# Four graph attention layers on 3125 nodes: where the edge attributes of the third layer are multiplied and summed

## The chip, the core and the metric

The kernel runs on one core of one Trainium2 chip (trn2). The metric is the device time of one execution in microseconds, as the median of three runs.

## What is computed

The graph has 3125 nodes with 256 numbers each and 50,000 edges, sorted by destination. Four layers follow one another, each behind a layer norm and a relu, each added to x. The second and the fourth layer have two rounds of attention, so there are six in all. Only the third layer (the fourth round) uses the edge attributes, 64 numbers an edge, in its logits. Cut to what matters here:

```python
def _L2_gnn_ref(h, w, snorm_n, edge_src, edge_dst, W_self, W_func, W_att):
    h_s = h @ W_self.T
    z = h @ W_func.T
    concat_z = jnp.concatenate([z[edge_src], z[edge_dst], w], axis=-1)
    e = jax.nn.leaky_relu(concat_z @ W_att.T, negative_slope=NEG_SLOPE)[:, 0]
    m = jax.ops.segment_max(e, edge_dst, num_segments=N)
    e_exp = jnp.exp(e - m[edge_dst])
    alpha = e_exp / jax.ops.segment_sum(e_exp, edge_dst, num_segments=N)[edge_dst]
    agg = jax.ops.segment_sum(alpha[:, None] * z[edge_src], edge_dst, num_segments=N)
```

The part of W_att that meets w is a vector of 64 numbers. The product of w with it, one number an edge, is called the edge term here; it depends on inputs only.

## The kernel before

The program is a string of stages, and each ends before the next begins: the preparation (prepare), then in turn seven node phases (node_phase, n = 0 to 6) and six edge passes (edge_pass, n = 0 to 5). The "third pass" is edge_pass with n = 2 and the "fourth" is n = 3, the only one whose layer has edge_term=True.

**The walk.** Edges are taken in tiles of 128, and two tiles make a unit. A table made in the preparation lists 220 units in the order in which the passes walk over them (a unit that spans two blocks of destinations stands in it twice). Eight tiles make a group, so a pass has 55 groups. The tables of the walk (src_of, dst_in_block, ends_here, edge_term) have an edge of the tile on each of 128 partitions and a column for each of 440 steps.

**The preparation.** VectorE counts where each unit stands (lines 276 to 289). GpSimd gathers the units' sources and destinations by that index (line 262). ScalarE's queue writes the destinations to DRAM in the order of the walk (lines 234 to 236) and reads them back shifted by one edge (line 240), and VectorE compares them (lines 307 and 308) to find where segments start and end. TensorE turns the tables (line 367) and VectorE copies them out of PSUM (line 336). The edge term is made here as well: SyncE loads the edge attributes in four chunks of 98 edges a partition (line 218), VectorE multiplies each by the weights att_e (line 296) and sums over the 64 (line 298). The result goes to DRAM (line 221), GpSimd gathers it in the order of the walk (line 267), and TensorE turns it with the other tables. On VectorE's queue the four chunks stand between line 289 and line 301.

**A pass.** Every engine runs the same slots, one for each group. GpSimd only issues gathers of source rows, eight in a slot (line 993), into a ring of four groups. SyncE loads penalties (line 973, called pens) and the bytes of the one-hot matrices (line 977), double-buffered. VectorE finds the maxima of the group's logits: tile_maxima (scans, lines 1033 to 1037), tile_chain (lines 1046 and 1049, which TensorE waits for), group_maxima (lines 1057 to 1062, which wait for TensorE's answer) and exponents (lines 1069 to 1086). In between it adds finished sums to acc (line 1115) and rescales (line 1105). In some passes it also multiplies some of the messages (line 1095), by weights that lie in PSUM; in the third pass all messages are ScalarE's (line 1296). TensorE transposes the source logits (line 1177), sums the messages of the group before last (line 1217, four matmuls in each of four places of a slot), and between these answers VectorE's steps. What each engine waits for is in semaphores; the order in each slot is written out by hand in the functions named slot.

**A node phase** takes 25 blocks of 128 nodes through load, norm, transpose (line 859) and projection (line 872), and stores x, h and the table of rows that the next pass gathers. GpSimd makes the inverse deviations (lines 787 and 789) that VectorE's line 562 waits for. VectorE's weights() (lines 545 and 549) waits for the weights' loads.

Of the kernel before, what the change touches and what calls it, by code (L numbers as in the profile page):

```python
# [107 lines left out]
MAX_RING = 4  # L108

# [39 lines left out]
def prepare(nc, ctx, st, io, sb):  # L149
# [3 lines left out]
    with ExitStack() as c:  # L153
# [3 lines left out]
        def sem(name):  # L157
# [8 lines left out]
        unit_i = tmp("unit_i", [P, WALK_ROWS], I32)  # L166
# [6 lines left out]
        ea_rows = tmp("ea_rows", [P, WALK_ROWS, UE])  # L173
# [11 lines left out]
        att_e = tmp("att_e", [P, EDGE_DIM])  # L185
        EPP = UNITS * UNIT
        NCH = 4
        CH = -(-EPP // NCH)
        ea_in = tmp("ea_in", [P, 2, CH * EDGE_DIM])
        ea_out = tmp("ea_out", [P, EPP])  # L190
        psum = [c.enter_context(nc.psum_tensor(f"turn{k}", [P, 512], F32)) for k in range(5)]

        s_in, s_att, s_t, s_b, s_ea_st, s_seq, s_sh, s_bi = (sem(n) for n in (
            "prep_in", "att_in", "unit_index", "block_store", "ea_store", "walk_dst_store", "shifted", "block_row"))
        s_eain = [sem("ea_in0"), sem("ea_in1")]
        s_g = [sem("src_got"), sem("dst_got"), sem("ea_got")]
        s_eadone, s_walk, s_mark, s_pen, s_turned, s_dve, s_link, s_chain, s_goes = (sem(n) for n in (
            "ea_chunk_done", "walk_f_ready", "marks_ready", "pen_store", "tables_turned", "prep_done",
# [4 lines left out]
        def _(sp):  # L203
# [8 lines left out]
            sp.dma_start(att_e[:, :], io["att"][2 * DIM:2 * DIM + EDGE_DIM].partition_broadcast(P)).then_inc(s_att, 16)  # L212
# [45 lines left out]
        def _(pool):  # L258
# [6 lines left out]
            pool.wait_ge(s_ea_st, 16)  # L265
            for k in range(WALK_ROWS):
                nc.gpsimd.indirect_dma_start(
                    out=ea_rows[:, k, :], out_offset=None, in_=io["ea_units"][:, :],
                    in_offset=bass.IndirectOffsetOnAxis(ap=unit_i[:, k:k + 1], axis=0)).then_inc(s_g[2], 16)

        @blk.vector
        def _(dve):
# [77 lines left out]
            dve.wait_ge(s_turned, 6)  # L350
            v.tensor_copy(sb["goes_on"][:, :], psum[0][:, 0:GROUPS])
            v.drain().then_inc(s_dve, 1)

        @blk.tensor
        def _(pe):
            pe.wait_ge(s_in, 128)
            for n, rows in enumerate((src_f, dst_f, ends, starts, ea_rows)):
# [4 lines left out]
                if n == 4:  # L362
                    pe.wait_ge(s_g[2], 16 * WALK_ROWS)
# [1087 lines left out]
```

## Time and profile before

| what | value |
|---|---|
| median of 3 runs | 4329.18 us (4327.34 to 4339.91) |
| the profiled execution's own time | 4343.25 us |
| its span in the profile | 4341.5 us |
| busy in the span | PE (TensorE) 3484.2 us (80%), DVE (VectorE) 2829.3 (65%), ACT (ScalarE) 2534.0 (58%), POOL (GpSimd) 2629.4 (61%) |
| mean granted clock of TensorE | 0.815 of full speed |
| traffic | 650.25 MB, mean 150 GB/s |

The span is one execution, from the first instruction to the last. PE and PEld are TensorE's matmuls and its loads of weights, SPq and ACTq are DMA issues by SyncE and ScalarE. "Busy" counts neither semaphore waits nor the issue of a DMA by SyncE or ScalarE. Where a row has [1.25 <-DMA ...], the engine had been idle for 1.25 us and what is named ended the wait. The shares are averages over stages with different limits.

### The profile page before, as it was taken

How to read it: one execution, taken by the hardware profiler on the slowest of the kernel's cores; microseconds unless marked ns; L12 is line 12 of the kernel's file. 1: busy time of each engine (PE TensorE's matmuls, PEld its weight loads, DVE VectorE, ACT ScalarE, POOL GpSimd, SP SyncE). 2: the span in 40 equal slices, each digit the busy share in tenths (PEclk: the TensorE clock that was granted, in tenths of full speed). 3: DMA queues.
4: the chain of work that ended last, by engine and by line, in shares of the span. 5: the costliest groups of instructions: out<-in, count | busy, mean ns of one | idle time of the engine just before them, and what ended most of it. 6: DMA issues, size and time to landing. Idle time of an engine off the chain costs nothing. (4 is left out here: it accounts for less than half of the span.)

```text
span 4341.5 us, 78141 instructions
## 1 busy us (share of the span) xinstructions
PE 3484.2 (80%) x15162; PEld 2494.2 (57%) x15163; DVE 2829.3 (65%) x9332; ACT 2534.0 (58%) x7613; POOL 2629.4 (61%) x2900
## 2 busy tenths in 40 slices
PE   0458989668999986889876989865999995689994
PEld 0236666436777765666654666643777774456663
DVE  7867777777888874444444455566778788454445
ACT  0147777438999974555534555533788872355552
POOL 0267777347777715777735777734777760577772
PEclk9977777778999996776787677777999998677766
DMA  4754444347777723444455444446777763444444
GB/s 169 218 149 127 128 128 128 90 148 223 218 218 218 219 81 105 120 119 120 120 134 145 118 120 119 119 118 198 223 221 221 220 193 84 107 120 120 119 119 130
DMA packets 330843, 650.25 MB, mean 150 GB/s; under 512 B 70969, under 2 KB 199322, under 8 KB 330202
## 3 DMA queue, kind: packets, MB, share of 16 engines
q0 software_dynamic: 155168, 467.51, 39.2%
q1 hardware_dynamic: 165344, 172.72, 13.4%
q10 hardware_dynamic: 10202, 8.69, 0.6%
q14 instruction: 96, 0.79, 0.1%
q8 instruction: 33, 0.54, 0.1%
HBM read 590.86 MB, written 57.78 MB: 149 GB/s over the span
## 5 line engine op out<-in xcount | busy, mean ns | idle before, releaser
L993 POOL DMA_INDIRECT e_rows<-dram_rows_table,src_of x2640 | 2499.0, 947 | 1158.4 <-issue 721.3
L1217 PE MATMUL e_ps_sum<-e_rows,e_onehot 128*128 128x260 f32 (+3 forms) x7040 | 2290.1, 468 | 44.2 <-DVE acc L1115 34.4
L1217 PEld LDWEIGHTS e_ps_sum<-e_rows,e_onehot 128*128 128x128 f32 x7040 | 1473.1, 226 | 326.5 <-issue 66.6
L1296 ACT ACTIVATE e_rows<-e_rows 128x64 f32<-128x64 f32 (+3 forms) x5500 | 1611.2, 378 | 0.2
L1264 ACT ACTIVATE e_onehot_T<-onehot_nodes 128x1024 bf16 (+1 forms) x330 | 348.0, 1054 | 1018.3 <-PE e_ps_logits L1187 965.7
L1115 DVE TENSOR_TENSOR acc<-acc,e_ps_sum 128x520 f32 (+3 forms) x1320 | 672.2, 509 | 268.4 <-PE e_ps_sum L1217 127.0
L1033 DVE TENSOR_TENSOR_SCAN e_ps_logits<-e_pens,e_ps_logits 8x128 f32<-8x128 bf16 (+2 forms) x330 | 138.0, 418 | 442.0 <-PE e_ps_logits L1177 439.7
L1303 ACT ACTIVATE e_onehot<-e_bytes_in 128x1024 f32<-128x1024 uint8 x330 | 345.4, 1047 | 44.3 <-PE e_ps_sum L1217 44.3
L1095 DVE TENSOR_TENSOR e_rows<-e_rows,e_ps_weights 128x512 f32<-128x512 f32 (+1 forms) x660 | 343.6, 556 | 0.0
L872 PE MATMUL n_ps_proj<-n_wx,n_hT 128*128 128x258 f32 (+5 forms) x1100 | 329.8, 445 | 0.0
L859 PE MATMUL n_ps_hT<-ident,n_h 128*128 128x128 f32 x400 | 85.2, 320 | 277.5 <-DVE n_h L562 210.2
L787 POOL TENSOR_TENSOR n_small<-n_small,eps 128x1 f32<-128x1 f32 x125 | 35.0, 280 | 390.8 <-DVE n_small L556 286.5
L821 ACT ACTIVATE n_hT<-n_ps_hT 128x256 f32<-128x256 f32 (+1 forms) x150 | 67.8, 452 | 346.4 <-PE n_ps_hT L859 345.6
L872 PEld LDWEIGHTS n_ps_proj<-n_wx,n_hT 128*128 128x128 f32 x1100 | 215.5, 216 | 80.9 <-issue 61.2
L1238 PEld LDWEIGHTS e_ps_chain<-e_links,spread 1*128 1x128 f32 (+2 forms) x660 | 108.6, 205 | 247.2 <-DVE e_links L1049 222.5
L859 PEld LDWEIGHTS n_ps_hT<-ident,n_h 128*128 128x128 f32 x400 | 48.0, 156 | 322.7 <-DVE n_h L562 209.0
L1238 PE MATMUL e_ps_chain<-e_links,spread 1*128 1x16 f32 (+2 forms) x660 | 141.5, 288 | 110.7 <-DVE e_links L1049 110.6
L1105 DVE TENSOR_TENSOR acc<-acc,e_ps_rho 128x256 f32 (+1 forms) x330 | 168.4, 510 | 80.9 <-DVE acc L1115 64.7
L1232 PEld LDWEIGHTS e_ps_chain<-e_ends,pick 8*128 8x128 f32 (+2 forms) x660 | 117.8, 222 | 176.3 <-DVE e_ends L1037 111.2
L1187 PE MATMUL e_ps_logits<-e_er_parts,e_onehot_T 128*128 x2640 | 160.2, 173 | 71.7 <-DVEq L1011 44.4
L1247 PEld LDWEIGHTS e_ps_chain<-ident,e_links 1*128 1x128 f32 (+2 forms) x660 | 117.9, 222 | 163.6 <-issue 82.3
L1187 PEld LDWEIGHTS e_ps_logits<-e_er_parts,e_onehot_T 128*128 128x128 bf16 x2640 | 122.7, 100 | 103.8 <-issue 85.2
(162 smaller groups left out, 3429.7 us busy)
## 6 DMA issues: line engine op xcount, KB each, us to landing
e_rows<-dram_rows_table,src_of POOLq DMA_INDIRECT x2640
e_bytes_in<-dram_onehot SPq DMA_DIRECT2D x330, 128.0 KB
e_pens<-dram_pen SPq DMA_DIRECT2D x1265, 8.0 KB
n_dst_bcast<-dram_dst_local SPq DMA_DIRECT2D x55, 256.0 KB, 3.9
ea_in<-in_edge_attr SPq DMA_DIRECT2D x4, 3136.0 KB, 10.9
dram_rows_table<-n_tb SPq DMA_DIRECT2D x75, 128.5 KB, 2.8
dram_x_mid<-n_x_out SPq DMA_DIRECT2D x75, 128.0 KB, 2.3
n_in_x<-dram_x_mid SPq DMA_DIRECT2D x75, 128.0 KB, 2.6
```

What stands on the lines that cost most here:

```text
L872: mm = nc.tensor.matmul(psum_f[t.b % 2][:, at:at + hi - lo], hT[:, t.b, k * P:(k + 1) * P], wx[:, k, lo:hi], start=(k == 0), stop=(k == L. ...
L993: nc.gpsimd.indirect_dma_start(out=rows[r][:, s, 0:L.row], out_offset=None, in_=io[f"rows{n}"][:, :], in_offset=bass.IndirectOffsetOnAxis( ...
L1033: v.tensor_tensor_scan(ps_el, pens[0:R8, p, 0, :], ps_el, LOW, ALU.add, ALU.max)
L1095: v.tensor_tensor(per_head(R[:, s, 0:F], H), per_head(R[:, s, 0:F], H), ps_weights[:, s:R8:GROUP].unsqueeze(2).to_broadcast([P, H, D]), AL ...
L1105: v.tensor_tensor(per_head(A[:, 0:F], H), per_head(A[:, 0:F], H), rho.unsqueeze(2).to_broadcast([P, H, D]), ALU.mult)
L1115: v.tensor_tensor(A, A, S, ALU.add).then_inc(st["added"].sem, 1)
L1187: mm = nc.tensor.matmul(ps_er[:, s, :, :].rearrange("p h c -> p (h c)"), onehot_T[:, s, :], er_parts[:, bass.ds(blocks[s // UNIT] * H, H), ...
L1217: mm = nc.tensor.matmul(ps_sum[k % sum_bufs][:, 512 * h:512 * h + HALF], onehot[:, q, s, :], rows[r][:, s, HALF * h:HALF * (h + 1)], start ...
L1238: nc.tensor.matmul(ps_links_all, sb["spread"][0:H, :], links[0:H, 0:20].rearrange("p (d s) -> p d s", d=2)[:, :, 0:GROUP], start=True, sto ...
L1264: nc.scalar.activation(onehot_T[:, :, :].rearrange("p s e -> p (s e)"), sb["onehot_T"][:, bass.ds(g * GE, GE)], ACT.Copy).then_inc(st["tur ...
L1296: m = nc.scalar.activation(R[:, s, h * D:(h + 1) * D], R[:, s, h * D:(h + 1) * D], ACT.Copy, scale=R[:, s, F + h:F + h + 1])
L1303: nc.scalar.activation(onehot[:, q, :, :].rearrange("p s d -> p (s d)"), bytes_in[:, q, :], ACT.Copy).then_inc(st["onehot"].sem, 1)
```

## The change

The chunks in the preparation go. In the third pass each slot now loads eight edges a partition (128x512 numbers, 256 KB), multiplies them by the weights, which ScalarE has copied into a part of a PSUM bank once, and sums them into eight columns of edge_term. The node phase behind it stores these 392 columns to DRAM, gathers them in the order of the walk, turns them on TensorE and writes edge_term again. The host pads the attributes to 440 edges a partition. The index unit_i is kept for that.

```diff
+EDGE_TERM_PASS = 2
@@ prepare
-        unit_i = tmp("unit_i", [P, WALK_ROWS], I32)
+        unit_i = sb["unit_i"]
...
-            for n in range(NCH):
-                w = min(CH, EPP - n * CH)
-                if n >= 2:
-                    sp.wait_ge(s_eadone, n - 1)
-                sp.dma_start(ea_in[:, n % 2, 0:w * EDGE_DIM],
-                             io["edge_attr"][:, n * CH * EDGE_DIM:(n * CH + w) * EDGE_DIM]).then_inc(s_eain[n % 2], 16)
-            sp.wait_ge(s_eadone, NCH)
-            sp.dma_start(io["ea_flat"][:, :], ea_out[:, :]).then_inc(s_ea_st, 16)
...
-            pool.wait_ge(s_ea_st, 16)
-            for k in range(WALK_ROWS):
-                nc.gpsimd.indirect_dma_start(
-                    out=ea_rows[:, k, :], out_offset=None, in_=io["ea_units"][:, :],
...
-            dve.wait_ge(s_att, 16)
-            for n in range(NCH):
-                w = min(CH, EPP - n * CH)
-                dve.wait_ge(s_eain[n % 2], 16 * (n // 2 + 1))
-                view = ea_in[:, n % 2, 0:w * EDGE_DIM].rearrange("p (j d) -> p j d", d=EDGE_DIM)
-                v.tensor_tensor(view, view, att_e[:, :].unsqueeze(1).to_broadcast([P, w, EDGE_DIM]), ALU.mult)
-                v.drain()
-                v.tensor_reduce(ea_out[:, n * CH:n * CH + w], view, AX_X, ALU.add).then_inc(s_eadone, 1)
@@ node_phase
+            if n == EDGE_TERM_PASS + 1:
+                sp.dma_start(io["ea_flat"][:, :], sb["edge_term"][:, 0:UNITS * UNIT]).then_inc(st["ea_store"].sem, 16)
             slots_of_nodes(slot, sp, n)
@@ VectorE
             slots_of_nodes(slot, dve, n)
+            if n == EDGE_TERM_PASS + 1:
+                dve.wait_ge(*st["ea_turned"].at(1))
+                by_half = psum_t[0][:, :].rearrange("p (j u) -> p j u", j=UNIT)
+                for j in range(UNIT):
+                    v.tensor_copy(sb["edge_term"][:, j:STEPS:UNIT], by_half[:, j, 0:WALK])
@@ GpSimd, ahead of its slots
+                if n == EDGE_TERM_PASS + 1:
+                    pool.wait_ge(*st["ea_store"].at(16))
+                    for k in range(WALK_ROWS):
+                        nc.gpsimd.indirect_dma_start(
+                            out=ea_rows[:, k, :], out_offset=None, in_=io["ea_units"][:, :],
+                            in_offset=bass.IndirectOffsetOnAxis(ap=sb["unit_i"][:, k:k + 1], axis=0)).then_inc(
+                                st["ea_got"].sem, 16)
@@ TensorE, behind its slots
+                if n == EDGE_TERM_PASS + 1:
+                    pe.wait_ge(*st["ea_got"].at(16 * WALK_ROWS))
+                    pe.wait_ge(*st["hT_sb"].at(BLOCKS))
+                    for k in range(WALK_ROWS):
+                        for j in range(UNIT):
+                            at = (j * WALK_ROWS + k) * P
+                            mm = nc.tensor.transpose(psum_t[0][:, at:at + P], ea_rows[:, k, j * P:(j + 1) * P],
+                                                     sb["ident"][:, :])
+                    mm.then_inc(st["ea_turned"].sem, 1)
@@ edge_pass
+        ps_weights, ps_att = ps_weights_all[:, 0:R8], ps_weights_all[:, 128:128 + EDGE_DIM]
@@ SyncE's slot, ahead of the penalties
+                if n == EDGE_TERM_PASS:
+                    if not c.at_least(1):
+                        sp.dma_start(att_e[:, :], io["att"][2 * DIM:2 * DIM + EDGE_DIM].partition_broadcast(P)).then_inc(
+                            st["att_in"].sem, 16)
+                    sp.wait_ge(*st["ea_used"].at(g - 1))
+                    wide_group = GROUP * EDGE_DIM
+                    sp.dma_start(ea_in[:, p, :], io["edge_attr"][:, bass.ds(g * wide_group, wide_group)]).then_inc(
+                        st[f"ea_in{p}"].sem, 16)
@@ VectorE
+            def edge_products(c):
+                if not c.at_least(1):
+                    dve.wait_ge(*st["att_ps"].at(1))
+                dve.wait_ge(*st[f"ea_in{c.p}"].at(16 * (c.half + 1)))
+                view = ea_in[:, c.p, :].rearrange("p (j d) -> p j d", d=EDGE_DIM)
+                v.tensor_tensor(view, view, ps_att.unsqueeze(1).to_broadcast([P, GROUP, EDGE_DIM]), ALU.mult)
+                v.drain()
+                v.tensor_reduce(sb["edge_term"][:, bass.ds(c.no * GROUP, GROUP)], view, AX_X, ALU.add).then_inc(
+                    st["ea_used"].sem, 1)
@@ VectorE's slot
                     tile_chain(c)
+                if c.within(0) and n == EDGE_TERM_PASS:
+                    edge_products(c)
                 if at_work:
                     messages(u, r, 0, 4)
                 if c.within(0):
                     group_maxima(c)
@@ ScalarE, ahead of its slots
+            if n == EDGE_TERM_PASS:
+                act.wait_ge(*st["att_in"].at(16))
+                nc.scalar.activation(ps_att, att_e[:, :], ACT.Copy).then_inc(st["att_ps"].sem, 1)
```

Lines of the new file are shifted against the old one by up to 26. On VectorE in the third pass, one slot from the scans that feed TensorE to the exponents read so before:

```order
L1046 SCALAR_TENSOR_TENSOR e_links<-chain_pen,e_ps_chain 1x8
L1049 ISA
L1049 SCALAR_TENSOR_TENSOR e_links<-chain_pen,e_links,e_ps_chain 1x9
L1057 TENSOR_REDUCE e_bound<-e_ps_chain 8x2
L1059 SCALAR_TENSOR_TENSOR e_seg<-e_pens,e_bound,e_seg 8x128
L1062 SCALAR_TENSOR_TENSOR e_top<-e_pens,e_bound,e_seg 8x128
```

And with the change:

```order
L1064 SCALAR_TENSOR_TENSOR e_links<-chain_pen,e_ps_chain 1x8
L1067 ISA
L1067 SCALAR_TENSOR_TENSOR e_links<-chain_pen,e_links,e_ps_chain 1x9
L1015 TENSOR_TENSOR e_ea_in<-e_ea_in,e_ps_weights 128x512
L1017 ISA
L1017 TENSOR_REDUCE edge_term<-e_ea_in 128x8
L1075 TENSOR_REDUCE e_bound<-e_ps_chain 8x2
L1077 SCALAR_TENSOR_TENSOR e_seg<-e_pens,e_bound,e_seg 8x128
L1080 SCALAR_TENSOR_TENSOR e_top<-e_pens,e_bound,e_seg 8x128
```

The product and the sum now stand between the scan and the reduce that waits for TensorE. On SyncE a slot of the third pass read so before:

```order
L971 REGISTER_ALU
L973 ISA
L973 DMA e_pens<-dram_pen 8x512
L977 ISA
L977 DMA e_bytes_in<-dram_onehot 128x1024
```

And with the change:

```order
L976 ISA
L976 DMA e_ea_in<-in_edge_attr 128x512
L978 REGISTER_ALU
L980 ISA
L980 DMA e_pens<-dram_pen 8x512
L984 ISA
L984 DMA e_bytes_in<-dram_onehot 128x1024
```

The load of attributes, with its wait (ISA) for the products of two slots before, has come ahead of the penalties.

## Rows read from the trace of the kernel before

**Rows 1.** Busy us of each engine (x instructions) in a stretch, granted TensorE clock, DMA share, GB/s
```profile
249.00:820.00 571.00, 495.95 (x1972) 345.06 (x1972) 400.79 (x1487) 413.12 (x1594) 414.00 (x437) 0.74 0.46 123
...
967.00:1581.00 614.00, 569.79 (x2852) 431.31 (x2852) 515.10 (x1434) 553.81 (x2033) 412.56 (x437) 0.97 0.73 208
...
1655.00:2227.00 572.00, 491.05 (x1976) 341.16 (x1974) 275.69 (x1158) 302.50 (x659) 414.66 (x439) 0.71 0.43 115
2227.00:2313.00 86.00, 55.77 (x258) 42.31 (x258) 39.47 (x117) 26.66 (x102) 22.92 (x52) 0.90 0.74 202
```

**Rows 2.** GpSimd's gathers of the third pass: ns min/median/max, first and last start
```profile
L993 POOL DMA_INDIRECT e_rows<-dram_rows_table,src_of x439: 942/946/1056, 1654.4 to 2202.1; - x147
```

**Rows 3.** Timeline of the preparation: start us, us, engine, line, [idle before <-releaser]
```profile
16.82 0.95 POOL L262 DMA_INDIRECT dst_rows<-in_dst_units,unit_i  x1 [0.30 <-issue]
17.49 6.69 DVE L296 TENSOR_TENSOR ea_in<-ea_in,att_e 128x6272 f32<-128x6272 f32 x1 [4.47 <-DMA ea_in<-in_edge_attr]
...
29.19 0.39 ACTq L234 DMA_DIRECT2D dram_walk_rows<-dst_rows  x1
...
33.30 0.39 ACTq L240 DMA_DIRECT2D dst_before<-dram_walk_rows  x1
...
72.53 0.69 DVE L307 TENSOR_TENSOR starts<-dst_rows,dst_before 128x512 f32<-128x512 int32 x1
...
86.06 0.88 DVE L340 MEMSET chain_pen<- 8x990 bf16 x1 [4.32 <-DMA chain_rows<-dram_chain]
```

**Rows 4.** DMA issues of 17.5 to 70.9 us, last number us to landing; then ea_rows
```profile
dst_after<-dram_walk_rows ACTq DMA_DIRECT2D x1, 256.0 KB, 8.3
...
dst_rows<-in_dst_units,unit_i POOLq DMA_INDIRECT x1, 11.5
...
DMA to landing us min/median/max: 2.8/3.1/3.4
```

**Rows 5.** VectorE's groups by shape, whole span: busy us, mean ns
```profile
L1095 DVE TENSOR_TENSOR e_rows<-e_rows,e_ps_weights 128x512 f32<-128x512 f32 x385 | 245.0, 667 | 0.0
...
L549 DVE TENSOR_REDUCE n_wx<-n_wtmp 128x8 f32<-128x512 f32 x4 | 2.5, 678 | 0.1
```

**Rows 6.** Idle of VectorE before line 1057, third pass: us, times
```profile
  PE e_ps_chain L1241: 56.6, 55
```

**Rows 7.** Timeline of the third pass, a slow slot and a fast one
```profile
1904.71 0.38 PE L1177 MATMUL e_ps_logits<-ident,e_rows 128*8 128x128 f32 x1 [0.33 <-DMA e_rows<-dram_rows_table,src_of]
...
1910.92 0.16 DVE L1057 TENSOR_REDUCE e_bound<-e_ps_chain 8x2 f32<-8x16 f32 x1 [1.92 <-PE e_ps_chain L1241]
...
1916.15 0.42 PE L1177 MATMUL e_ps_logits<-ident,e_rows 128*8 128x128 f32 x1
...
1935.01 0.38 PE L1177 MATMUL e_ps_logits<-ident,e_rows 128*8 128x128 f32 x1
...
1939.73 0.16 DVE L1057 TENSOR_REDUCE e_bound<-e_ps_chain 8x2 f32<-8x16 f32 x1 [0.71 <-PE e_ps_chain L1241]
...
1944.77 0.38 PE L1177 MATMUL e_ps_logits<-ident,e_rows 128*8 128x128 f32 x1 [1.25 <-DMA e_rows<-dram_rows_table,src_of]
```

**Rows 8.** First pass: products in a slot (timeline), idle of VectorE before line 1057
```profile
442.31 1.05 DVE L1095 TENSOR_TENSOR e_rows<-e_rows,e_ps_weights 128x256 f32<-128x256 f32 x3
...
  PE e_ps_chain L1241: 5.3, 11
```

**Rows 9.** Timeline of the node phase behind the third pass, its start and its end
```profile
2231.84 1.43 DVE L545 TENSOR_TENSOR n_wtmp<-n_wx,n_avec 128x256 f32<-128x256 f32 x4 [3.47 <-DMA n_avec<-in_a]
...
2236.03 0.38 DVE L562 TENSOR_SCALAR n_h<-n_x_out,n_small 128x256 f32<-128x256 f32 x1
...
2301.44 3.63 PE L872 MATMUL n_ps_proj<-n_wx,n_hT 128*128 128x258 f32 x16
...
2310.85 1.01 POOL L993 DMA_INDIRECT e_rows<-dram_rows_table,src_of  x1 [11.02 <-POOLq L432]
```

**Rows 10.** Timeline of the preparation, GpSimd's first gather of ea_rows
```profile
73.18 1.46 POOL L267 DMA_INDIRECT ea_rows<-dram_ea_flat,unit_i  x1 [55.42 <-DMA dram_ea_flat<-ea_out]
```

More of the change, by code:

```diff
@@ L172, in prepare @@
         dst_after = tmp("dst_after", [P, WALK_ROWS, UE], I32)
-        ea_rows = tmp("ea_rows", [P, WALK_ROWS, UE])
         src_f = tmp("src_f", [P, WALK_ROWS, UE])
@@ L184, in prepare @@
         first_row = tmp("first_row", [P, P])
[L185 to L198, printed above, removed]
+        psum = [c.enter_context(nc.psum_tensor(f"turn{k}", [P, 512], F32)) for k in range(4)]
+        s_in, s_t, s_b, s_seq, s_sh, s_bi = (sem(n) for n in (
+            "prep_in", "unit_index", "block_store", "walk_dst_store", "shifted", "block_row"))
+        s_g = [sem("src_got"), sem("dst_got")]
+        s_walk, s_mark, s_pen, s_turned, s_dve, s_link, s_chain, s_goes = (sem(n) for n in (
+            "walk_f_ready", "marks_ready", "pen_store", "tables_turned", "prep_done",
             "chain_store", "chain_rows_in", "goes_ready"))
@@ L264, in _ @@
                         in_offset=bass.IndirectOffsetOnAxis(ap=unit_i[:, k:k + 1], axis=0)).then_inc(s, 16)
-            pool.wait_ge(s_ea_st, 16)
-            for k in range(WALK_ROWS):
-                nc.gpsimd.indirect_dma_start(
-                    out=ea_rows[:, k, :], out_offset=None, in_=io["ea_units"][:, :],
-                    in_offset=bass.IndirectOffsetOnAxis(ap=unit_i[:, k:k + 1], axis=0)).then_inc(s_g[2], 16)
         @blk.vector
@@ L327, in _ @@
             v.drain().then_inc(s_mark, 1)
-            for n, dst in enumerate((sb["src_of"], sb["dst_in_block"], sb["ends_here"], None, sb["edge_term"])):
+            for n, dst in enumerate((sb["src_of"], sb["dst_in_block"], sb["ends_here"], None)):
                 dve.wait_ge(s_turned, n + 1)
@@ L349, in _ @@
             v.drain().then_inc(s_goes, 1)
-            dve.wait_ge(s_turned, 6)
+            dve.wait_ge(s_turned, 5)
             v.tensor_copy(sb["goes_on"][:, :], psum[0][:, 0:GROUPS])
@@ L356, in _ @@
             pe.wait_ge(s_in, 128)
-            for n, rows in enumerate((src_f, dst_f, ends, starts, ea_rows)):
+            for n, rows in enumerate((src_f, dst_f, ends, starts)):
                 if n == 0:
@@ L361, in _ @@
                     pe.wait_ge(s_mark, 1)
-                if n == 4:
-                    pe.wait_ge(s_g[2], 16 * WALK_ROWS)
                 for k in range(WALK_ROWS):
@@ L456, in node_phase @@
             tb = tmp("tb", [P, R, L.row + L.extra])
+        if n == EDGE_TERM_PASS + 1:
+            ea_rows = tmp("ea_rows", [P, WALK_ROWS, UE])
         if n == 0:
@@ L877, in _ @@
                 slots_of_nodes(slot, pe, n)
+                if n == EDGE_TERM_PASS + 1:
+                    pe.wait_ge(*st["ea_got"].at(16 * WALK_ROWS))
[6 more added lines that the diff above has]
+                    mm.then_inc(st["ea_turned"].sem, 1)
     if L:
@@ L933, in edge_pass @@
         drop = tmp("drop", [P, 2, H])
+        if n == EDGE_TERM_PASS:
+            att_e = tmp("att_e", [P, EDGE_DIM])
+            ea_in = tmp("ea_in", [P, 2, GROUP * EDGE_DIM])
         ps_logits = c.enter_context(nc.psum_tensor(f"e{n}_ps_logits", [P, 512], F32))
-        ps_weights = c.enter_context(nc.psum_tensor(f"e{n}_ps_weights", [P, 512], F32))[:, 0:R8]
+        ps_weights_all = c.enter_context(nc.psum_tensor(f"e{n}_ps_weights", [P, 512], F32))
+        ps_weights, ps_att = ps_weights_all[:, 0:R8], ps_weights_all[:, 128:128 + EDGE_DIM]
         ps_sum = [c.enter_context(nc.psum_tensor(f"e{n}_ps_sum{b}", [P, 2048 // sum_bufs], F32))
@@ L1000, in _ @@
             v = nc.vector
+            def edge_products(c):
[4 more added lines that the diff above has]
+                v.tensor_tensor(view, view, ps_att.unsqueeze(1).to_broadcast([P, GROUP, EDGE_DIM]), ALU.mult)
+                v.drain()
+                v.tensor_reduce(sb["edge_term"][:, bass.ds(c.no * GROUP, GROUP)], view, AX_X, ALU.add).then_inc(
+                    st["ea_used"].sem, 1)
             def split_er():
@@ L1308, in slot @@
                     turned(g + 2)
+            if n == EDGE_TERM_PASS:
+                act.wait_ge(*st["att_in"].at(16))
+                nc.scalar.activation(ps_att, att_e[:, :], ACT.Copy).then_inc(st["att_ps"].sem, 1)
             slots_of_pass(slot, act, ring)
@@ L1339 @@
     "rows0", "rows1", "rows2", "rows3", "message_act", "gathering",
+    "att_in", "att_ps", "ea_in0", "ea_in1", "ea_used", "ea_store", "ea_got", "ea_turned",
 ]
@@ L1351, in build @@
             "src_of": keep("src_of", [P, STEPS], I32),
+            "unit_i": keep("unit_i", [P, WALK_ROWS], I32),
             "dst_in_block": keep("dst_in_block", [P, STEPS]),
@@ L1419 @@
         "dst_last": dst.reshape(UNITS, UE)[:UNITS - 1, UE - 1],
-        "edge_attr": pad(x["edge_attr_64"], EP, 0).reshape(P, UNITS * UNIT * EDGE_DIM),
+        "edge_attr": np.pad(pad(x["edge_attr_64"], EP, 0).reshape(P, UNITS * UNIT * EDGE_DIM),
+                            ((0, 0), (0, (STEPS - UNITS * UNIT) * EDGE_DIM))),
         "iota": np.arange(512, dtype=np.float32),
```

1 line of the change is left out of this document (removed).

## The prediction

> **What bounds the kernel now.** I read the busy time of each stretch first, because the program is a string of stages (preparation, seven node phases, six edge passes) and what a microsecond is worth depends on the stage. The reader is to see in [rows 1] that the first pass (249 to 820 us) and the third (1655 to 2227 us), whose VectorE work differs by 125 us (400.79 against 275.69), take the same 571 to 572 us. What they share is GpSimd at 414 us. The gathers show why: 439 of the third pass's 440 are recorded, the first issued at 1654.4 and the last at 2202.1 us [rows 2]. That is 547.7 / 439 = 1.248 us for each (0.946 us of operation and 0.30 us to the next), so 9.98 us for a slot of eight. **The third pass is paced by the issue of its gathers**, and VectorE is busy for under half of it.
>
> The preparation is different. The timeline of its start [rows 3] shows VectorE alone at work from 17.49 us on: eight operations of 6.69 us, four products and four sums. The next thing on the path, the comparison at line 307, starts at 72.53 us although its inputs were issued at 33.30 us. So here VectorE bounds, and what it does before line 307 is paid in full unless something else is late.
>
> **Part 1, what leaves the preparation.** Eight operations by 6.69 us are 53.5 us, and there are 4.5 us of waiting for their input ahead of the first. They don't all come back, because line 307 then waits for something else: the round trip of the destinations through DRAM. Its steps are in [rows 3, 4]. The last gather of destinations is issued at 16.82 us. Today it lands 11.5 us later, but 3.1 MB loads of edge attributes share the engines; the same form of gather without them (ea_rows, at 73 us) landed 2.8 to 3.4 us after its issue. I take 3.2, so 20.0 us. ScalarE's queue needed 4.1 us from storing the rows (29.19) to loading them shifted (33.30): 24.1 us. The shifted loads, 256 KB each, took up to 8.3 us to land, again beside an attribute load; the 4.1 us just named hold the landing of a store of that size and 1.7 us of issues ahead of the last, so 2.4 to 4.1 us bound an undisturbed one. I take 3.4 for the two loads, since nothing else of size is left in the queues: 27.5 us. **Line 307 starts 72.5 - 27.5 = 45.0 us earlier.** The ends: if the first loads of the kernel also land sooner and every landing is at its best, 50 us; if the shifted loads keep their 8.3 us, 40 us. The Trainium skill (SBUF — State Buffer, "The DMA setup-cost knee") says that a transfer costs about 2 us whatever its size, plus its bytes over 436 GB/s. By that rule the two loads would take an estimated 3.2 us and this part would save 45.2 us, where the row of 8.3 us would leave it at 40.1; no row here has two such loads undisturbed. Behind line 307 nothing is won: VectorE goes on to wait 4.32 us, until 86.06, for the chain rows [rows 3]. The two copies of edge_term, which go, stand ahead of that wait, and the rows don't depend on them. Taken at 0.
>
> **Part 2, what the third pass gets.** VectorE's listing shows where: between line 1067 (the scan that feeds TensorE) and the reduce of e_bound. Each of 55 slots gets a product of 128x512 with the weights read from PSUM, and a sum of 512 to 8. The nearest rows [rows 5] are 0.667 us (a 128x512 product with a PSUM operand) and 0.678 us (the reduction of the same size). With the drain between them and the overlap behind it this is 1.35 us a slot, 74 us in the pass. They stand in the place where VectorE waits for TensorE anyway: 56.6 us over 55 slots, 1.03 us a slot [rows 6]. TensorE has two kinds of slot, as its granted clock goes between 1.2 and 2.4 GHz (0.71 of full speed on average, [rows 1]). A slow one takes 11.44 us from one transpose of source logits to the next and VectorE waits 1.92 us in it, so the new work hides completely [rows 7]. A fast one takes 9.76 us, of which 1.25 us are a wait for gathered rows, so 8.51 us of TensorE's own, and VectorE waits 0.71 us; there 1.35 - 0.71 = 0.64 us would show on TensorE's chain: 9.15 us, still under the 9.98 us of the gathers. The first pass is the proof at hand [rows 8]: it has three products of 0.4 us, 1.05 us together, in the same place, its waits there are only 5.3 us over 11 slots, and it takes 571 us. So I take **0 us for the slots** and 0.4 us for the last one, behind which no gather runs (1.35 - 1.03, rounded up). SyncE's listing shows one load of 256 KB more a slot, 14.4 MB, ahead of the load of penalties. It is issued two slots ahead of its use. The pass goes from 115 to about 140 GB/s; the second pass moves 208 GB/s [rows 1] and its GpSimd time, 412.56 us for 437 operations, is no longer. Cost 0. ScalarE's copy of the weights into PSUM and its wait for a 32 KB load stand at the pass's start, under the first slot's eight gathers (10 us): 0.
>
> **Part 3, what the node phase behind it gets.** SyncE issues a 200 KB store first, so every load behind it is 0.3 to 0.4 us later, and the weights that VectorE waits for at 2231.84 us [rows 9] stand behind 200 KB more. The two gathers wait on GpSimd ahead of its norms: 3 us for the store's landing and 3 for two gathers put the first norm at about 2232 us, and VectorE wants it at 2236.03 us, behind the weights; hidden, with 4 us to spare. At the end TensorE's four transposes and VectorE's two copies (2 us by estimate: a transpose is no longer than a fast matmul, a copy of 220 shorter than the 512 of [rows 5]) follow the last projections, which end at 2305.1 us, while the last stores hold the next pass's first gather until 2310.85; hidden. The phase moves 202 GB/s with the DMA engines 74% busy [rows 1], so 0.46 MB more are at most 2.3 us. Ends 0 and 2.4; I take **1.5 us**, the late weights plus a little traffic.
>
> **The sum.** -45.0 + 0.4 + 1.5 = **-43 us** against the profiled execution, 4343.3 us, which gives 4300. That execution is 14 us above the median of the runs, 4329.2 us, so the median of the changed kernel should be 4329 - 43 = **4286 us**, 1.0% faster. About 0.3% (13 us) is what a measurement of this kernel can tell from no change.
>
> **Rivals.**
> - **The round trip was slow by itself (0.06).** If the gather's 11.5 us and the loads' 8.3 us are not the attributes' fault, line 307 starts at 28.3 + 4.1 + 8.3 = 40.7 us and only 32 us are saved: 4299. For it: these are the only landings of those very transfers. Against it: the undisturbed rows of like size [rows 4].
> - **TensorE's chain becomes the bound of the third pass (0.10).** Half slots of 11.44 and half of 9.15 us are 10.30 on average, 0.32 over the gathers' pace: 55 x 0.32 = 18 us back, 4304. For it: today the two kinds average 9.98, exactly the pace. Against it: the first pass, and that the share of slow slots is not fixed; a TensorE that falls behind stops waiting for rows.
> - **The clock stays at 1.2 GHz in the third pass (0.04), the case on the other side.** TensorE now waits for VectorE in its fast slots and looks idler there. If the granted clock then stayed low, every slot would be 11.44 us: 55 x 1.46 = 80 us more, 4366, slower. It costs all that was won once slots average 0.78 us over the pace (70% of them slow), and shows as slower from 81%. Against it: at the low level TensorE has no idle time of its own left, and the first pass holds 0.74 with VectorE fuller [rows 1]. The Trainium skill (TensorE: Matmul & The Clock Gate, "HAM oscillation — how this bites in real kernels") says that idle stretches between bursts of matmuls drop the clock to half and that the loss comes from that; the trace agrees as far as the third pass has 0.71 where the fuller second has 0.97.
> - **VectorE's new work holds up the gathers (0.02).** One gather in the preparation took 1.46 us instead of about 1.0 beside a product of two SBUF tensors [rows 10]. If each slot's gathers lost all of 1.35 us: 74 us, 4360. Against it: in the first pass 275 products with a PSUM operand leave them at 0.946 us, and the longest of the third pass is 1.056.
>
> **How the numbers follow.** My forecast has 0.78. Its own range is 4276 to 4296 (40 to 50 us saved, the phase's 0 to 2.4 us, some us between runs). The range 4276 to 4306 adds the first two rivals and leaves out the slower ones and stray runs. Faster by over 0.3%: 0.93 (forecast and the first two). Within 0.3%: 0.02 (a partial clock loss). Slower: 0.05 (the rest of the last two).
>
> **What would show it.** Right: the comparison of line 307 (278 in the new file) starts at about 27.5 us; the third pass's gathers still span 548 us; the new product takes 0.67 us and the sum 0.68; the wait before e_bound falls from 56.6 to under 10 us; the granted clock of the pass stays within 0.70 to 0.76; the node phase behind is 1 to 2 us longer. Wrong: a gap between gathers that TensorE ends, a granted clock under 0.65, or the shifted rows landing after 35 us.

## The result, and the profile after

The changed kernel takes **4297.7 us** (median of 4 runs, 4294.8 to 4300.9), against 4329.6 for the kernel before (4 runs): a ratio of 0.992, 95% interval 0.990 to 0.994. That is faster, 32 us by the medians, and 12 us slower than the predicted 4286: inside the full range of 4276 to 4306, but outside the 4276 to 4296 that the forecast gave for its own mechanism. A repetition on another chip (*change_again*, below) saved 28.7 us. One run in this document, of the kernel *moved*, fell in a slower state (4658.8 us at a granted clock of 0.62) and is left out; with it the median of *moved* would be 4289.5 us and not 4287.6. The profiled execution took 4300.9 us with a span of 4299.1, so it is 42.4 us shorter than the profiled one of before, which stood 14 us above its median.

First the busy time of each stretch of the changed kernel, in the columns of [rows 1]: the first pass, the third, and the node phase behind the third.

```profile
202.00:773.00 571.00, 492.22 (x1971) 343.58 (x1970) 398.94 (x1485) 413.71 (x1594) 415.05 (x438) 0.74 0.45 123
1607.00:2187.00 580.00, 487.95 (x1980) 349.25 (x1980) 339.86 (x1268) 305.27 (x661) 414.81 (x439) 0.71 0.49 138
2187.00:2273.00 86.00, 57.27 (x262) 43.83 (x262) 40.15 (x119) 26.38 (x101) 24.51 (x54) 0.88 0.74 205
```

The third pass now needs 580 us where it needed 572 [rows 1]. GpSimd's busy time, 414.81 us, is the old 414.66, and the granted clock is the old 0.71. VectorE is busy for 64 us more, by the new operations. The gathers of that pass say the same more exactly (minimum, median and maximum in ns; first and last start):

```profile
L1000 POOL DMA_INDIRECT e_rows<-dram_rows_table,src_of x440: 940/946/1054, 1605.3 to 2161.9; - x147
```

They are as short as before [rows 2] but span 556.6 us. The same 440 spanned 549.0 before (1653.1 to 2202.1; the row in [rows 2] leaves out the first of them): **7.6 us were added between the gathers, not in them**.

Next the preparation, as a timeline with the columns of [rows 3]:

```profile
15.18 0.94 POOL L245 DMA_INDIRECT dst_rows<-in_dst_units,unit_i  x1 [0.30 <-issue]
...
23.54 0.39 ACTq L217 DMA_DIRECT2D dram_walk_rows<-dst_rows  x1
23.62 0.43 DVE L272 CAST src_f<-src_rows 128x512 f32<-128x512 int32 x1 [12.24 <-DMA dst_rows<-in_dst_units,unit_i]
...
27.04 0.49 ACTq L223 DMA_DIRECT2D dst_after<-dram_walk_rows  x1
...
29.99 0.69 DVE L278 TENSOR_TENSOR starts<-dst_rows,dst_before 128x512 f32<-128x512 int32 x1 [4.90 <-DMA dst_after<-dram_walk_rows]
...
44.03 0.88 DVE L311 MEMSET chain_pen<- 8x990 bf16 x1 [6.15 <-DMA chain_rows<-dram_chain]
...
47.67 0.35 SPq L476 DMA_DIRECT2D n_in_x<-in_x  x1
```

The comparison (now line 278) starts at 29.99 us against 72.53 [rows 3], 42.5 us sooner. The releaser has changed: VectorE no longer works up to it, but waits 12.24 us for the gathered destinations and 4.90 us for the shifted ones. The node phase's first load goes out at 47.67 us; before it went out at 89.70, so the preparation as a whole is 42.0 us shorter. The landings of that stretch (KB each, us from issue to landing):

```profile
dst_before<-dram_walk_rows ACTq DMA_DIRECT2D x1, 256.0 KB, 2.7
dst_after<-dram_walk_rows ACTq DMA_DIRECT2D x1, 256.0 KB, 2.9
...
dst_rows<-in_dst_units,unit_i POOLq DMA_INDIRECT x2, 9.3
...
dram_walk_block<-block_i ACTq DMA_DIRECT2D x1, 1.0 KB, 8.6
```

With no attribute load in the way the shifted loads land in 2.9 us instead of 8.3 [rows 4]. The gathers still take 9.3 us, the last of them 8.3. All four land between 21.7 and 23.5 us, although they were issued over 3.9 us.

Now the exchange of VectorE with TensorE in one slot of the third pass, cut from 10.28 us between two transposes of source logits (1954.78 and 1965.06):

```profile
1958.74 0.21 DVE L1067 TENSOR_TENSOR_SCAN e_links<-chain_pen,e_links,e_ps_chain 1x9 f32<-1x9 f32 x1
1958.88 0.66 DVE L1015 TENSOR_TENSOR e_ea_in<-e_ea_in,e_ps_weights 128x512 f32<-128x512 f32 x1
...
1959.25 0.37 PE L1261 MATMUL e_ps_chain<-pick,ident 8*128 8x16 f32 x2
...
1959.55 1.14 PE L1237 MATMUL e_ps_sum<-e_rows,e_onehot 128*128 128x257 f32 x4
1959.70 0.69 DVE L1017 TENSOR_REDUCE edge_term<-e_ea_in 128x512 f32 x1 [0.17 <-issue]
1960.31 0.15 DVE L1075 TENSOR_REDUCE e_bound<-e_ps_chain 8x2 f32<-8x16 f32 x1
...
1960.96 0.34 DVE L1080 SCALAR_TENSOR_TENSOR e_top<-e_pens,e_bound,e_seg 8x128 f32<-8x128 bf16 x1
...
1961.35 0.38 PE L1267 MATMUL e_ps_chain<-ident,e_links 1*128 1x1 f32 x2 [0.67 <-DVE e_top L1080]
...
1963.18 2.08 PE L1237 MATMUL e_ps_sum<-e_rows,e_onehot 128*128 128x257 f32 x4
```

TensorE has the chain's result ready at 1959.62 us, VectorE comes for it at 1960.31, and TensorE, done with its four sum matmuls at 1960.69, then waits 0.67 us for what is computed from it. The four sum matmuls of 1959.55 take 1.14 us and those of 1963.18 take 2.08, and the granted clock is 1.00 in the first stretch and 0.50 in the second: both levels of the clock occur within one slot. Two kinds of slot, as [rows 7] made me see them, was too coarse a picture. The fast slots are gone, too: from the 31st to the 52nd slot, one transpose of source logits to the next takes 10.0 to 10.6 us now and took 8.6 to 11.4 before, at the same mean clock.

What TensorE waited for over 500 us (total us, times, longest), before (1706 to 2206 us):

```profile
PE e_ps_chain L1238 <- DVE e_links L1049: 25.9, 32, 1.2
PE e_ps_logits L1177 <- DMA e_rows<-dram_rows_table,src_of: 13.7, 16, 2.6
```

and with the change (1660 to 2160 us):

```profile
PE e_ps_chain L1258 <- DVE e_links L1067: 38.4, 37, 1.2
PE e_ps_chain L1267 <- DVE e_top L1080: 15.4, 27, 0.7
```

The wait for gathered rows is gone and 27.9 us of waiting for VectorE have come. In the repetition the same two waits are 28.0 and 17.2 us. **The bound of the third pass has changed sides**: before, gathers set the pace; now they wait for buffers that TensorE frees late. The distance from the end of a slot's last gather to the slot's transpose was mostly 1.9 to 3.3 us before; it rose to 5.1 us in the sixth slot, and shorter slots of TensorE brought it back by the fifteenth. With the change it never comes back and climbs to 7.4 us over 30 slots. From there gaps stand between the gathers, 7.7 us in all (none before), and slots take 10.25 us (10.00 before).

Summed by place: the preparation -42.0, the third pass +7.6, the last gather of the third pass to the first of the fourth +0.6 (108.7 to 109.3) make -33.8. The medians differ by 31.9. The other 8.6 us between the two profiles are spread over stages that nobody touched, 4.4 of them in the first node phase (155.8 us against 151.4). That phase took 152.9 to 158.0 us in the kernels below, none of which changed it, so this is scatter and not a gain.

### The profile page after: what moved, and what is told of

It is laid out like the page before. It is cut to its first block and busy times, and to the rows that moved or that the text cites. A ratio compares the mean times of both kernels' runs of the same rounds, so it can differ in the third digit from the quotient of the medians.

```text
span 4299.1 us, 78504 instructions
## 1 busy us (share of the span) xinstructions
PE 3471.9 (81%) x15162; PEld 2497.2 (58%) x15163; DVE 2840.2 (66%) x9434; ACT 2536.0 (59%) x7614; POOL 2629.0 (61%) x2900
## 3 DMA queue, kind: packets, MB, share of 16 engines
q1 hardware_dynamic: 172688, 174.30, 13.5%
```

## The experiments

Diffs are against the changed kernel. Twelve kernels ran in three groups; within a group all ran on one chip, with the kernel before beside them (4333.3, 4338.5 and 4333.6 us), and ratios are to it. "The pass" is the span from the first to the last gather of the third pass: 549.0 us before, 556.6 with the change.

**Theory 1**: VectorE's new work lengthens the exchange with TensorE at that one place, and TensorE's chain becomes the bound. **Rivals**: the added traffic (theory 2), or gathers held up by VectorE (theory 3). The first group takes the parts apart.

**moved**: the same work, at the end of VectorE's slot.

```
                 if c.within(0):
                     tile_chain(c)
-                if c.within(0) and n == EDGE_TERM_PASS:
-                    edge_products(c)
...
                     add(w, last_unit, blocks[last_unit])
+                if c.within(0) and n == EDGE_TERM_PASS:
+                    edge_products(c)
```

> The product and the sum stand at the end of VectorE's slot, ahead of its 2.3 us wait for the next transpose, everything else as in the change. Theory 1 (they lengthen the exchange between VectorE and TensorE where the change puts them): the third pass's gathers span 549 us again instead of 556.6, the wait before e_bound is back at 50 to 57 us, and the kernel is some 8 us faster than the change, about 4290 us. Theory 2 (the 14.4 MB of loads slow the pass): 556 us, no difference. Theory 3 (VectorE's product holds up GpSimd): 556 us, no difference, since it is issued just as often.

**none**: no loads and no products in the third pass.

```
-                    sp.dma_start(ea_in[:, p, :], io["edge_attr"][:, bass.ds(g * wide_group, wide_group)]).then_inc(
-                        st[f"ea_in{p}"].sem, 16)
...
+                        v.memset(sb["edge_term"][:, :], 0.0)
...
-                if c.within(0) and n == EDGE_TERM_PASS:
-                    edge_products(c)
```

> No load, product or sum in the third pass; edge_term is set to zero, so the edge attributes are left out of the logits. What is left of the change is the preparation's gain and the node phase's cost. All theories: the gathers of the third pass span 549 us; the kernel takes 4329.6 - 46.4 + 0.6 = 4284 us, up to 4290. The first gather of the first pass stays at about 199 us.

**loads**: the loads alone.

```
-                v.tensor_tensor(view, view, ps_att.unsqueeze(1).to_broadcast([P, GROUP, EDGE_DIM]), ALU.mult)
-                v.drain()
-                v.tensor_reduce(sb["edge_term"][:, bass.ds(c.no * GROUP, GROUP)], view, AX_X, ALU.add).then_inc(
+                v.tensor_copy(sb["edge_term"][:, bass.ds(c.no * GROUP, 1)], ea_in[:, c.p, 0:1]).then_inc(
```

> The loads stay, the product and the sum go (VectorE copies one number a slot; edge_term is zero otherwise, so the edge attributes are left out). Theory 1: gathers span 549 us, as without anything. Theory 2: 556 us, as in the change. Theory 3: 549 us.

**products**: the products alone.

```
-                    sp.wait_ge(*st["ea_used"].at(g - 1))
+                    if not c.at_least(2):
...
-                dve.wait_ge(*st[f"ea_in{c.p}"].at(16 * (c.half + 1)))
+                if not c.at_least(2):
+                    dve.wait_ge(*st[f"ea_in{c.p}"].at(16))
```

> The loads are made in the first two slots only, the product and the sum in all 55 (on what lies in the buffers, so the edge terms are of the wrong edges). Theory 1: gathers span 556 us, as in the change, and TensorE's lag behind them grows in the same way to about 7 us. Theory 2: 549 us. Theory 3: 556 us.

| kernel | us | ratio (95%) | the pass | wait before e_bound |
|---|---|---|---|---|
| moved | 4287.6 | 0.989 (0.987 to 0.991) | 549.3 | 56.2 us, 55 times |
| none | 4288.3 | 0.990 (0.988 to 0.991) | 549.2 | 59.0, 55 |
| loads | 4292.0 | 0.990 (0.989 to 0.992) | 549.8 | 55.1, 55 |
| products | 4294.9 | 0.992 (0.990 to 0.993) | 555.7 | 0.9, 2 |

Only the kernel with the products in the old place has the longer pass. The loads cost at most 0.6 us of it, so traffic falls as a cause. The same products at the end of the slot cost nothing, so VectorE's busy time as such falls too, and with it theory 3, since the product is issued as often in *moved*. In *moved* TensorE's waits are those of before (1660 to 2160 us, columns as above):

```profile
PE e_ps_chain L1258 <- DVE e_links L1067: 23.3, 30, 1.2
PE e_ps_logits L1197 <- DMA e_rows<-dram_rows_table,src_of: 10.2, 15, 1.5
```

The second group asks how the cost grows, what the weights in PSUM are worth, and why the preparation's gathers land late.

**doubled**: product and sum twice.

```
                 v.drain()
+                v.tensor_reduce(sb["edge_term"][:, bass.ds(c.no * GROUP, GROUP)], view, AX_X, ALU.add)
+                v.drain()
+                v.tensor_tensor(view, view, ps_att.unsqueeze(1).to_broadcast([P, GROUP, EDGE_DIM]), ALU.mult)
+                v.drain()
```

> The product and the sum are made twice in each slot in the place of the change (the second time on the first one's result, so the edge terms are other numbers). Theory 1, with slots of 10.25 us in the change's steady state (TensorE's chain) against 9.98 of the gathers: another 1.4 us stands in full on the exchange, slots of 11.2 to 11.7 us, the third pass's gathers span 610 to 640 us and the kernel takes 4350 to 4380 us, slower than the kernel before. Theory 2 (a fixed disturbance, by the clock or by traffic, and not the length of the work in that place): under 570 us.

4378.8 us, ratio 1.009 (1.008 to 1.011), **slower than before the change**. The pass takes 627.0 us and its slots about 11.6, as theory 1 had it; a disturbance that does not depend on the length of the work would have stayed under 570. The waits (1660 to 2160 us) show where:

```profile
PE e_ps_chain L1271 <- DVE e_top L1084: 89.3, 43, 2.3
PE e_ps_chain L1262 <- DVE e_links L1071: 21.9, 32, 1.2
```

Once the cover is used up, a further 1.43 us a slot costs 70.4 / 55 = 1.28 us a slot, nearly all of it (1.24 against the pass of *change_again*); the first 1.43 us cost 0.14 to 0.18.

**sbuf_in_place** and **sbuf_moved**: the weights read from SBUF, in the change and in *moved*. Both have this edit and no copy on ScalarE:

```
-                v.tensor_tensor(view, view, ps_att.unsqueeze(1).to_broadcast([P, GROUP, EDGE_DIM]), ALU.mult)
+                v.tensor_tensor(view, view, att_e[:, :].unsqueeze(1).to_broadcast([P, GROUP, EDGE_DIM]), ALU.mult)
```

> The weights are read from SBUF and ScalarE's copy into PSUM goes, all else as in the change. If VectorE's product with two SBUF operands shuts GpSimd out only while GpSimd reads its indices: a gather or none a slot is up to 0.5 us longer, while GpSimd has gaps of 0.3 us a slot anyway behind TensorE, so 556 to 565 us for the gathers of the third pass. If the place of the weights doesn't matter: 556.6 us, and no gather over 1.06 us. The product takes 0.68 us instead of 0.66.

> As moved, with the weights in SBUF. Here the gathers are the bound, so every gather that is held up is paid: if one in each slot lost the 0.5 us of the preparation's row, 549 + 27 = 576 us for the third pass's gathers; if the index reads meet the product only now and then, 550 to 556 us with some gathers of 1.1 to 1.5 us; if the place of the weights doesn't matter, 549.3 us and 4289.5 us as moved.

They give 4307.7 us (0.993, 0.991 to 0.994) with a pass of 562.5, and 4305.9 us (0.993, 0.991 to 0.994) with 559.6. These passes are 10.3 us over *moved* and 5.9 over the change (3.6 over *change_again*). 562.5 lies in the 556 to 565 us expected of *sbuf_in_place*; 559.6 lies between the two figures expected of *sbuf_moved*, 550 to 556 and 576. *sbuf_moved*, a gather that starts with the product beside it (timeline, columns as in [rows 3]):

```profile
1753.78 0.95 POOL L1000 DMA_INDIRECT e_rows<-dram_rows_table,src_of  x1 [0.30 <-PE e_ps_sum L1237]
...
1755.03 1.53 POOL L1000 DMA_INDIRECT e_rows<-dram_rows_table,src_of  x1 [0.30 <-issue]
1755.06 0.67 DVE L1015 TENSOR_TENSOR e_ea_in<-e_ea_in,e_att_e 128x512 f32<-128x512 f32 x1
```

34 of its 440 gathers are longer than 1.0 us, 32 of them start between 0.45 us behind the product's start and 0.03 ahead of it, and the mean is 0.970 us instead of 0.947. That makes 10.6 us in 440 gathers, all of the 10.3 us. A gather that starts 0.1 us or more ahead of the product keeps its 0.95 us here. In the change itself none exceeds 1.054. In *sbuf_in_place* the longer gathers make 13.5 us, and no gap is left between gathers: they pace the pass again. So the weights in PSUM are worth their copy. The Trainium skill (SBUF — State Buffer, "Who interferes with whom") says that a VectorE instruction with two SBUF inputs contends with a GpSimd instruction that reads SBUF, and that one with at most one SBUF input, outside VectorE's 2-port modes, does not. These traces agree, 1.53 against 0.95 us.

**early**: *moved*, and a small load on ScalarE's queue and one gather on GpSimd at the program's start.

```
+            act.dma_start(early_lane[:, :], io["lane"][:, :]).then_inc(s_early, 16)
...
+            nc.gpsimd.indirect_dma_start(
+                out=early_rows[:, :], out_offset=None, in_=io["src_units"][:, :],
+                in_offset=bass.IndirectOffsetOnAxis(ap=no_unit[:, 0:1], axis=0)).then_inc(s_early_rows, 16)
```

> As moved, and the preparation begins with one small load on ScalarE's queue and one gather on GpSimd's, both into tensors that nothing uses. Theory A (the first transfer of a queue is the slow one: the first gathers landed after 8.3 to 10.2 us and the first store of ScalarE after 8.6, where later ones took 2.0 to 4.9): the last gather of destinations lands 3 to 5 us after its issue, line 278's comparison starts 4 us earlier than at 30 us, and the kernel takes some 4285 us. Theory B (those landings are slow for what they are, gathers by a fresh index and numbers scattered one by one): no change, 4289 us.

4295.3 us, 0.990 (0.989 to 0.992), no gain. Its early gather landed after 5.4 us, and the real ones were as slow as ever (us to landing; then the cast that waits for them):

```profile
early_rows<-in_src_units,no_unit POOLq DMA_INDIRECT x1, 5.4
...
dst_rows<-in_dst_units,unit_i POOLq DMA_INDIRECT x2, 10.3
```

```profile
24.60 0.43 DVE L284 CAST src_f<-src_rows 128x512 f32<-128x512 int32 x1 [13.10 <-DMA dst_rows<-in_dst_units,unit_i]
```

So Theory A is wrong: the late landings are no price of a queue's first use. Their cause stays open.

The third group tests whether covered work is free, and whether the clock takes part.

**half**: the product in its place, the sum at the end of the slot.

```
                 v.tensor_tensor(view, view, ps_att.unsqueeze(1).to_broadcast([P, GROUP, EDGE_DIM]), ALU.mult)
+
+            def edge_sums(c):
+                view = ea_in[:, c.p, :].rearrange("p (j d) -> p j d", d=EDGE_DIM)
                 v.drain()
...
+                if c.within(0) and n == EDGE_TERM_PASS:
+                    edge_sums(c)
```

> The product stays in the place of the change, the sum stands at the end of VectorE's slot. Theory 1, taken further (what counts is how much of the inserted work is longer than VectorE's old wait there, 0.7 us in a fast slot and 1.9 in a slow one, and the ring of four groups swallows the first 5 us of lag): 0.75 us are covered, the third pass's gathers span 549 to 550 us and TensorE's lag stays under 4 us. If it is any work in that place that costs, in proportion: 553 us.

**filled**: the change, and on TensorE three matmuls of the identity, unused, ahead of its wait for the links.

```
+                if summing and c.within(0) and n == EDGE_TERM_PASS:
+                    pe.wait_ge(*st["added"].at(GROUP_UNITS * u + 3 - sum_bufs))
+                    for k in range(3):
+                        nc.tensor.matmul(ps_sum[2][:, 384:512], ident[:, :], ident[:, :], start=True, stop=True)
                 if c.within(0):
                     pe.wait_ge(*st["links_sb"].at(g + 1))
```

> As the change, but TensorE makes three matmuls that nothing reads in each slot of the third pass while it waits for VectorE's scan. Theory 1a (the granted clock takes part: TensorE idles behind VectorE, the clock falls for part of each slot, and that is what makes slots of 10.25 us): the granted clock of the pass rises from 0.71 to over 0.85, slots are under 9.98 us when it lags, and the gathers span 549 to 552 us. Theory 1b (the exchange is as long as it is at any clock): the clock rises or not, slots stay at 10.2 us or over, and the gathers span 556 us or more, by the 0.8 us of matmuls where they are in the way up to 570.

**change_again** and **moved_again** repeat the change and *moved* on this chip.

> The changed kernel again, on the chip of moved_again: gathers of the third pass span 555 to 558 us, some 7 us more than moved_again.

> moved again, on the same chip as the changed kernel: gathers of the third pass span 549 to 550 us; 5 to 8 us faster than change_again.

| kernel | us | ratio (95%) | the pass | largest distance gather to transpose |
|---|---|---|---|---|
| half | 4290.8 | 0.990 (0.988 to 0.991) | 549.2 | 3.5 us |
| filled | 4293.2 | 0.991 (0.990 to 0.993) | 549.1 | 5.3 |
| change_again | 4305.0 | 0.993 (0.992 to 0.995) | 558.9 | 7.4 |
| moved_again | 4297.3 | 0.991 (0.990 to 0.993) | 548.9 | 4.1 |

The repetitions hold the difference, though the pass of *change_again* is longer than the 555 to 558 us expected. *half* still waits before e_bound (19.5 us, 25 times), so its product stays under the cover and the pass is as fast as ever. In *filled* VectorE does all of the new work in the change's place, and still the pass takes 549.1 us. Its stretch from 1660 to 2160 us (columns as in [rows 1]):

```profile
1660.00:2160.00 500.00, 447.13 (x2083) 328.53 (x2083) 301.20 (x1143) 273.33 (x596) 377.15 (x399) 0.81 0.53 145
```

and of the change:

```profile
1660.00:2160.00 500.00, 436.60 (x1764) 311.80 (x1763) 296.08 (x1125) 270.39 (x587) 372.44 (x394) 0.72 0.50 143
```

Three more matmuls a slot raise the granted clock from 0.72 to 0.81 (over 0.85 was expected), and the sum matmuls get shorter. In the same 500 us, the change and then *filled* (busy us, mean ns):

```profile
L1237 PE MATMUL e_ps_sum<-e_rows,e_onehot 128*128 128x257 f32 x784 | 320.5, 550 | 0.0
L1237 PE MATMUL e_ps_sum<-e_rows,e_onehot 128*128 128x257 f32 x796 | 295.0, 506 | 0.7 <-issue 0.4 <-ACT e_rows L1320 0.2
```

The three matmuls themselves take 45.8 us, but most of that lies where TensorE waited for the links anyway: that wait falls from 38.4 to 7.3 us. So the faster clock gives back more than the three cost. *filled* still waits for e_top, more than the change does, and has time to wait for gathered rows again:

```profile
PE e_ps_chain L1271 <- DVE e_top L1080: 22.9, 37, 0.7
...
PE e_ps_logits L1197 <- DMA e_rows<-dram_rows_table,src_of: 4.5, 9, 1.1
```

On this chip *moved* is 7.7 us under the change (4288.4 to 4297.9 against 4302.5 to 4306.7, no overlap), and 10.0 us shorter in the pass. *half* (4287.2 to 4295.3) and *moved* are the best correct versions found; these runs don't tell them apart. What the order within a slot saves is firm in the pass (548.9 to 549.3 us in every such kernel); the totals scatter by several us for reasons outside the third pass.

## Why the prediction was right, and where it was wrong

- **The number: inside the range, in part by luck.** The forecast's own range ended at 4296; 4297.7 and, in the repetition, 4305.0 us were caught only by the 10 us that the two rivals added, and one of them happened. By the sum's own parts the profiles give -42.0 for the preparation (forecast -45.0), +7.6 for the third pass (+0.4) and +0.6 behind it (+1.5), together -33.8 us and not -43. That the two profiled executions differ by 42.4 us is chance: 8.6 us of it lie in stages that nobody touched.
- **VectorE bounded the preparation: right.** -42.5 us at the comparison, forecast -45.0; in the repetition the comparison starts at 31.38 us, 41.2 us sooner. The terms missed in both directions. The last gather landed 8.3 us after its issue where I took 3.2, 5.1 us more: the row I leaned on (the undisturbed gathers of ea_rows, [rows 4]) was a gather at another place of the program, and the 11.5 us were mostly the gathers' own, as the first rival said. What made up for it: the program's first VectorE operation came 1.6 us sooner (8.38 us against 10.02), and the store to the shifted loads took 3.1 instead of 4.1 us. The two loads took 3.4 us, as forecast, from the first one's issue (26.62) to the comparison (29.99). The Trainium skill (SBUF — State Buffer, "The DMA setup-cost knee"), by which I had estimated 3.2 us for them, agrees with this trace to 0.2. So rival 1 was right on the gathers and wrong on the loads, for which it kept the 8.3 us.
- **"Behind line 307 nothing is won": right.** The wait for the chain rows even grew, from 4.32 to 6.15 us, and 0.5 us of the gain went there.
- **The sizes of the new operations: right.** Product 0.66 us (forecast 0.67), sum 0.69 (0.68), 0.17 us of drain between them in 48 of 55 slots; 1.43 us from the product's start to the start of the e_bound reduce, forecast 1.35. The wait before e_bound fell from 56.6 to 1.4 us.
- **"I take 0 us for the slots": wrong.** Measured +7.6 us, and +9.9 in the repetition. The work that doesn't fit under VectorE's wait was sized rightly, 0.64 us for a fast slot against the 0.67 us that TensorE waits in the slot shown and 0.57 on average over its 27 waits. What failed is the step to "9.15 us, still under the 9.98 us of the gathers". It judged the slack from one fast slot, but TensorE needs its short slots to make up for the long ones of 11.44 us. The view that holds the slack was at hand: TensorE waited 13.7 us for gathered rows in 50 slots, 0.27 us a slot, and it can lose no more than that before it sets the pace. It lost 27.9 us more to VectorE than before (19.3 in the repetition, where its sum matmuls were longer as well, 559 ns on average against 545 before). Slots of 10.25 us stand 0.25 us over the pace; over 55 slots that is 13.8 us, of which the buffers ahead of TensorE absorbed 5.5 (the distance from 1.9 to 7.4 us), and 8.3 are left, near the measured 7.6.
- **The pace of 9.98 us was a misread row.** 547.7 us were divided by 439, but the row starts at the second gather, so these are 438 steps. All 440 are recorded, and 549.0 / 439 = 1.251 us makes 10.00 us a slot.
- **"The first pass is the proof at hand": it was none.** Its products in that place take 1.05 us against 1.43, and they fit: from 250 to 800 us of the kernel before, TensorE waited for e_top only 3 times, 2.4 us in all, against 27 times and 15.4 us over 500 us of the changed third pass.
- **Rival 2, TensorE's chain becomes the bound: it happened**, at about half its price. Its slots of 10.30 us were close to the measured 10.25; the 18 us left out what the buffers absorb. Its weight of 0.10 was too low. That the cause is the place in the exchange is shown by *moved*, *products*, *half* and *doubled*. The mean granted clock of the pass did not fall with the change; *filled* shows that the slot's length hangs on it all the same, since a higher one takes the loss away. Why the clock falls when it does within a slot was not tested.
- **Traffic at 0, the last slot and the node phase at 0.4 + 1.5: small, as forecast.** The loads cost 0.6 us of the pass. From the last gather to the next pass's first it took 108.7 us before, 109.3 with the change and 109.5 in the repetition, but 105.7 to 106.8 in *moved*, *moved_again*, *half*, *loads* and *none*, which have the same work in the node phase. There TensorE ends the pass 2.8 to 3.2 us behind the last gather, in the change 6.2. So the lag costs some 3 us more behind the pass, and of the forecast 1.5 us for the node phase nothing shows.
- **The clock stays low, and gathers are held up: neither happened.** The clock of the pass is 0.71 as before and the longest gather 1.054 us. The second is a real danger all the same: with the weights in SBUF the pass is 4 to 10 us longer.

## What to carry to other kernels

Work put into an engine's wait was free here only up to the slack of the engine that it waits for. Read that slack from the waits of the partner for the pacing engine, summed over the stage and not from a single slot: slots that look roomy may be the ones that make up for the others. Put work without a partner at the end of the engine's slot, where nobody waits behind it. A landing time holds for its place in the program: before a transfer is taken to be slowed by its neighbours, look for small transfers near it that are as slow.

## What the runs showed of the hardware that was not expected

- Three unused matmuls a slot, mostly in TensorE's idle time, made a pass shorter that TensorE bounded: granted clock 0.72 to 0.81, mean sum matmul 550 to 506 ns, the pass 556.6 or 558.9 to 549.1 us.
- Beside a product of two SBUF tensors a gather of 0.95 us takes up to 1.53 us (1.64 in *sbuf_in_place*) if it starts with the product (1755.03 and 1755.06) and less the later it starts in it. It hit 32 of 440 in *sbuf_moved*, 10.3 us of a pass paced by gathers and not the product's whole time in every slot.
- Near the program's start some small transfers land late: gathers issued from 11 to 15 us after 8.3 to 10.4 us, and a store of 1 KB after 8.6, with the DMA engines far from full (the whole stretch from 8 to 50 us moved 54 GB/s). What holds them is open.
